# Packing the work behind the scan steps of a merged MoE, recurrence and binarised FFN program

### Which function is being tuned?

```python
def step(state, inp):
    xb_t, xd_t = inp
    state = jnp.tanh(state @ A.T + xb_t)
    out = state @ C.T + xd_t
    return (state, out)
final_state, outs = jax.lax.scan(step, state0, (xB, xD))
y = _layernorm(out_seq + x, ln_w, ln_b)
h = jax.nn.gelu(jnp.einsum('bth,fh->btf', y, W1) + b1, approximate=False)
y = y + jnp.einsum('btf,hf->bth', h, W2) + b2
...
# routed FFN: 8 experts of 128 -> 256 -> 128, every expert computed, top 2 weighted
h_mid = jax.nn.gelu(jnp.einsum('th,ehf->etf', x, moe_w1))
expert_out = jnp.einsum('etf,efh->eth', h_mid, moe_w2)
```

### What was edited?

The slots are no longer proportional to assumed times. From the first piece on, each step of the scan takes one piece (runs of whole up products, and the first down tiles of a group, share one slot), `pause` leaves a few steps without a piece, and once the list is through the remaining steps of the group have none. Some pieces change places: the mix product comes behind expert 1's up products, `p_turn2` and what follows one expert later, the q/k/v products lie between the down tiles of expert 6, and the router product is in the dense part. `last_orders` and, on VectorE, `last_but_one` and `last` are plans of their own for groups 6 and 7. In them "z" of group 6 runs inside the scan of group 7, and no longer behind the scan. ScalarE's places follow the new slots.

```diff
@@ -605,7 +605,8 @@
         up, down, turn = [bank(f"up{i}") for i in range(2)], bank("down"), bank("turn")
         post_misc, pre_misc = bank("post_misc"), bank("pre_misc")
         RING = [up[0], up[1], down]
-        FIRST = {"a": 0, "r": FC, "z": 2 * FC}
+        FIRST = {"a": 0, "r": FC, "z": 2 * FC, ("r", GROUPS - 2): 3 * FC, ("z", GROUPS - 2): 4 * FC, ("r", GROUPS - 1): 0,
+                 ("z", GROUPS - 1): FC}
         W1 = {"a": S["bin1"], "r": S["mlp1"], "z": S["bin1"]}
         W2 = {"a": S["bin2"], "r": S["mlp2"], "z": S["bin2"]}
...
@@ -647,11 +648,11 @@
 
         def misc(k, g):
 
-            return pre_misc if k in ("a", "p") or (k, g) == ("z", GROUPS - 2) else post_misc
+            return pre_misc if k in ("a", "p") or (k, g) in (("z", GROUPS - 3), ("z", GROUPS - 2)) else post_misc
 
         def up_bank(k, g, c):
 
-            return (post_misc, scan[1])[c % 2] if (k, g) == ("a", 0) else RING[(FIRST[k] + c) % 3]
+            return (post_misc, scan[1])[c % 2] if (k, g) == ("a", 0) else RING[(FIRST.get((k, g), FIRST[k]) + c) % 3]
 
...
@@ -1046,23 +1055,55 @@
                     if real(g + 2):
                         k_statistics("a", g + 2, grp(g + 2))
                         k_norm("a", g + 2, grp(g + 2))
-                    if real(g + 1):
-                        v_update_bin("a", g + 1)
-                        k_statistics("p", g + 1, grp(g + 1))
-                        k_norm("p", g + 1, grp(g + 1))
+                    logits_and_scores(g + 2)
+                    v_update_bin("a", g + 1)
+                    k_statistics("p", g + 1, grp(g + 1))
+                    k_norm("p", g + 1, grp(g + 1))
                     if real(g - 1):
                         v_update_mlp(g - 1)
                         k_statistics("z", g - 1, grp(g - 1))
-                    if real(g + 1):
-                        v_nT("p", g + 1)
+                    v_nT("p", g + 1)
                     if real(g - 1):
                         k_norm("z", g - 1, grp(g - 1))
                     if real(g - 2):
                         v_update_bin("z", g - 2)
+                    if real(g + 3):
+                        v_weights(g + 3)
+
+                def last_but_one(g):
+
+                    v_nT("a", g + 1)
+                    v_nT("z", g - 2)
+                    v_mix(g - 1)
+                    k_norm("r", g - 1, mixed)
+                    v_update_bin("a", g + 1)
+                    v_nT("r", g - 1)
+                    k_statistics("p", g + 1, grp(g + 1))
+                    v_resid(g - 1)
+                    k_norm("p", g + 1, grp(g + 1))
+                    v_nT("p", g + 1)
+                    v_update_mlp(g - 1)
+                    k_statistics("z", g - 1, grp(g - 1))
+                    k_norm("z", g - 1, grp(g - 1))
+                    v_update_bin("z", g - 2)
+
+                def last(g):
+
+                    v_nT("z", g - 2)
+                    v_mix(g - 1)
+                    k_norm("r", g - 1, mixed)
+                    v_update_bin("z", g - 2)
+                    v_nT("r", g - 1)
+                    v_resid(g - 1)
+                    v_update_mlp(g - 1)
+                    k_statistics("z", g - 1, grp(g - 1))
+                    k_norm("z", g - 1, grp(g - 1))
+                    v_nT("z", g - 1)
+                    v_update_bin("z", g - 1)
 
                 for half in state:
-                    last = dve.memset(half[:, :], 0.0)
-                last.then_inc(s_zero, 1)
+                    zeroed = dve.memset(half[:, :], 0.0)
+                zeroed.then_inc(s_zero, 1)
                 dve.memset(scores[:, :, :, :], MASKED)
                 dve.drain()
                 v_stats(0)
...
@@ -1192,8 +1234,9 @@
                 elif k == "p":
                     pe.wait_ge(k_x["a"], ONE + g + 1)
                 elif k == "z":
-                    pe.wait_ge(k_x["z"], ONE + (g if g != GROUPS - 2 else 0))
-                    pe.wait_ge(k_nT["p"], ONE + clip(g + 2))
+                    pe.wait_ge(k_x["z"], ONE + g)
+                    if misc(k, g) is pre_misc:
+                        pe.wait_ge(k_nT["p"], ONE + GROUPS)
                 turn_tiles(xn[k][g % 2], k_turn[k], misc(k, g))
 
             def ring_free(pe, k, g, c, before):
@@ -1236,7 +1279,7 @@
             def k_down_tile(pe, k, g, s):
                 if s == 0:
                     pe.wait_ge(k_h[k], ONE + FC * (g + 1))
-                    if k == "z" and g < GROUPS - 2:
+                    if k == "z" and misc(k, g) is post_misc and g < GROUPS - 1:
                         pe.wait_ge(k_x["r"], ONE + g + 2)
                 for c in range(FC):
                     ins = nc.tensor.matmul(misc(k, g)[:, s * 128:(s + 1) * 128], hidden[k][c][:, s * 128:(s + 1) * 128],
@@ -1258,6 +1301,7 @@
                     pe.wait_ge(s_tanh, ONE + 128 * (g + 1))
                     pe.wait_ge(k_nT["z"], ONE + clip(g if g < GROUPS - 1 else g - 1))
                     pe.wait_ge(k_x["z"], ONE + clip(g - 1))
+                    pe.wait_ge(k_x["r"], ONE + g)
                     pe.wait_ge(k_h["a"], ONE + FC)
                 for s in (2 * part, 2 * part + 1):
...
@@ -1268,28 +1312,24 @@
                 if part:
                     ins.then_inc(s_out, 1)
 
-            NS = {up_whole: 900, k_up_whole: 900, up_half: 480, down_tile: 500, k_turn_tiles: 1000, p_turn1: 1000, p_turn2: 1000, p_turn3: 1000,
-                  p_qkv: 740, p_proj: 1000, p_router: 500, k_up_half: 480, k_down_tile: 1000, input_product: 900,
-                  mix_tiles: 1000}
-
             def between(e, m, f, j, g):
 
                 out_ = []
-                if e == 2 and real(j):
+                if e == 3 and real(j):
                     out_ += [(p_turn2, (j,))]
-                if e == 3 and real(j):
+                if e == 4 and real(j):
                     out_ += [(p_proj, (j,))]
-                if e == 3 and real(g - 1):
+                if e == 4 and real(g - 1):
                     out_ += [(k_turn_tiles, ("r", g - 1))]
-                if e == 4 and real(f):
+                if e == 5 and real(f):
                     out_ += [(p_turn1, (f,))]
-                if e == 4 and g >= 0 and real(g + 1):
+                if e == 5 and g >= 0 and real(g + 1):
                     out_ += [(k_turn_tiles, ("a", g + 1))]
-                if e == 5 and real(f):
+                if e == 6 and real(f) and not (real(m) and g >= 0):
                     out_ += [(p_qkv, (f, s)) for s in range(NB)]
-                if e == 6 and real(j):
+                if e == 7 and real(j):
                     out_ += [(p_turn3, (j,))]
-                if e == 7 and real(j):
+                if e == 7 and real(j) and g < 0:
                     out_ += [(p_router, (j,))]
                 return out_
 
@@ -1303,54 +1343,90 @@
                     order += [(down_tile, (m, 0, s)) for s in range(NB)]
                 if real(g - 2) and g - 2 != GROUPS - 2:
                     order += [(k_turn_tiles, ("z", g - 2))]
-                if real(g - 1):
-                    order += [(mix_tiles, (g - 1, i)) for i in range(2)]
                 for e in range(EXPERTS):
                     if e:
                         order += ups(e + 1)
+                    if e == 1 and real(g - 1):
+                        order += [(mix_tiles, (g - 1, i)) for i in range(2)]
                     if real(m) and e:
-                        order += [(down_tile, (m, e, s)) for s in range(NB)]
+                        for s in range(NB):
+                            order += [(down_tile, (m, e, s))]
+                            if e == 6 and g >= 0 and real(m + 2):
+                                order += [(p_qkv, (m + 2, s))]
                     order += between(e, m, m + 2, m + 1, g)
                 return order
 
+            def k_ups(k, i, before, cs):
+                return [(k_up_half, (k, i, c, half, before)) for c in cs for half in range(2)]
+
+            def k_run(k, i, before, cs):
+                return [(k_up_whole, (k, i, c, before)) for c in cs]
...
+
+            def k_downs(k, i, part):
+                return [(k_down_tile, (k, i, s)) for s in part]
+
             def dense_order(g):
 
-                a, r, z = (k if real(i) else None for k, i in (("a", g + 1), ("r", g - 1), ("z", g - 2)))
-                ups = lambda k, i, before, cs: [(k_up_half, (k, i, c, half, before)) for c in cs for half in range(2)
-                                                if k]
-                wholes = lambda k, i, before, cs: [(k_up_whole, (k, i, c, before)) for c in cs if k]
-                downs = lambda k, i, part: [(k_down_tile, (k, i, s)) for s in part if k]
-                ra, rr = ("a", g + 1) if a else None, ("r", g - 1)
-                order = wholes(a, g + 1, None, range(3))
-                order += ups(a, g + 1, None, (3,))
-                order += ups(r, g - 1, ra, (0, 1))
-                order += downs(a, g + 1, range(NB))
```

(164 more changed lines are left out.)

### What does the profiler show before the change?

How to read it: one execution, slowest core, us unless ns; L and a number is a source line. 1 busy time by engine, 2 the same in 40 slices (tenths; PEclk the granted TensorE clock), 3 DMA queues, 4 the chain that set the end, 5 groups by cost and what they waited for, 6 DMA issues and landing times.

```text
span 2300.1 us, 36406 instructions
## 1 busy us (share of the span) xinstructions
PE 1856.1 (81%) x13438; PEld 1328.0 (58%) x13438; DVE 1010.4 (44%) x3005; ACT 830.5 (36%) x2192; POOL 193.5 (8%) x314
## 2 busy tenths in 40 slices
PE   2889995848688596758788998999989999978776
PEld 1666674536474474726655655666666666645555
DVE  3666654866777767645522223223232221121102
ACT  1444443546556464413333223233242222322222
POOL 1212201000010000021101001010000000000000
PEclk8999996979789697859986558577595555765557
DMA  5000000000000000000000000000000000000000
GB/s 151 1 1 1 0 1 1 2 1 3 2 2 2 1 2 2 2 0 1 1 1 1 1 0 1 0 1 5 1 5 1 1 5 0 1 5 1 5 0 14
DMA packets 12015, 13.06 MB, mean 6 GB/s; under 512 B 1649, under 2 KB 10641, under 8 KB 11281
## 3 DMA queue, kind: packets, MB, share of 16 engines
q1 hardware_dynamic: 11840, 10.77, 1.8%
HBM read 8.67 MB, written 2.10 MB: 5 GB/s over the span
## 4 chain that ended last, share of the span: by engine, by line
issue 53%; POOL 3%; POOLq 2%; PE 0%; DVE 0%; ACT 0%; ACTq 0%; SPq 0%; DVEq 0%
POOL m_pairs L706 1%; POOLq L673 1%; POOL m_root_p L716 0%; POOL m_roots L697 0%; POOL m_root_r L716 0%; POOLq L715 0%; POOL m_root_a L716 0%; POOL m_root_z L716 0%; PE m_post_misc L1242 0%; PE m_down L1231 0%; PE m_up L1231 0%; POOLq L688 0%; POOL m_roots L690 0%; POOLq L686 0%; POOLq L684 0%
## 5 line engine op out<-in xcount | busy, mean ns | idle before, releaser
L1514 ACT ACTIVATE m_state<-m_scan 32x4 f32<-32x4 f32 x1024 | 166.3, 162 | 776.8 <-PE m_scan L1369 776.0
L1369 PEld LDWEIGHTS m_scan<-m_state,rnnA 128*32 128x32 f32 x2048 | 173.4, 131 | 375.3 <-issue 191.8
L1369 PE MATMUL m_scan<-m_state,rnnA 128*32 128x4 f32 x2048 | 262.0, 198 | 107.4 <-ACT m_state L1514 107.4
L882 DVE SCALAR_TENSOR_TENSOR x_all<-m_down,m_weight,x_all 128x128 f32<-128x128 f32 x256 | 71.9, 343 | 447.6 <-PE m_down L1180 447.6
L1180 PE MATMUL m_down<-moe,m_hT 128*128 128x128 f32 x1024 | 242.2, 390 | 4.8 <-ACT m_hT L1460 3.7
L1180 PEld LDWEIGHTS m_down<-moe,m_hT 128*128 128x128 f32 x1024 | 193.9, 272 | 14.0 <-ACT m_hT L1460 5.7
L1170 PE MATMUL m_up<-m_x2T,moe 128*128 128x256 f32 x384 | 189.8, 606 | 5.0 <-ACT m_hT L1460 5.0
L2157 DVE TENSOR_TENSOR att_big<-at_ring,att_big 128x512 f16<-128x512 f32 x192 | 123.9, 685 | 49.0 <-ACT att_big L1839 48.2
L286 PEld LDWEIGHTS f_down<-moe,f_hT 128*128 128x128 f32 x1024 | 125.6, 195 | 27.9 <-issue 26.5
L1839 ACT ACTIVATE att_big<-at_ring 128x512 f16<-128x512 f32 x192 | 111.4, 596 | 66.1 <-PE at_ring L1972 64.0
L277 PE MATMUL f_up<-f_x2T,moe 128*128 128x512 f32 x256 | 123.6, 608 | 5.8 <-ACT f_hT L193 5.8
(11 more groups left out here) (330 smaller groups left out, 3217.5 us busy)
## 6 DMA issues: line engine op xcount, KB each, us to landing
x_all<-in_x SPq DMA_DIRECT2D x4, 512.0 KB, 6.0
moe<-in_moe SPq DMA_DIRECT2D x2, 1024.0 KB, 6.0
out<-x_all SPq DMA_DIRECT2D x8, 256.0 KB, 2.3
bin<-in_bin SPq DMA_DIRECT2D x2, 256.0 KB, 7.4
mlp<-in_mlp SPq DMA_DIRECT2D x2, 256.0 KB, 5.9
att_big<-in_att_wq SPq DMA_DIRECT2D x1, 512.0 KB, 10.0
att_big<-in_att_wk SPq DMA_DIRECT2D x1, 512.0 KB, 12.0
att_big<-in_att_wv SPq DMA_DIRECT2D x1, 512.0 KB, 13.9
```

What stands on the lines that cost most here:

```text
L1369: nc.tensor.matmul(scan[b][0:STATE, NB * t:NB * (t + 1)], rnnA[:, :], last, start=False, stop=(t == 127), skip_group_check=True).then_inc( ...
L1514: nc.scalar.activation(state[b][0:STATE, NB * t:NB * (t + 1)], scan[b][0:STATE, NB * t:NB * (t + 1)], ACT.Tanh).then_inc(s_tanh, 1)
```

### How long did it take before?

| what | value |
|---|---|
| time, median of 3 runs | 2315.91 us |
| the profiled execution's own time | 2301.93 us |
| its span in the trace | 2300.1 us |
| granted TensorE clock, mean | 0.745 |
| TensorE busy | 1856.1 us (81%) |
| VectorE busy | 1010.4 us (44%) |
| ScalarE busy | 830.5 us (36%) |
| GpSimd busy | 193.5 us (8%) |
| tanh of the scan, x1024 | first starts at 1137.3 us, last at 2249.1 us |

### What was predicted before the run?

The scan was taken as pieces plus bare steps, with only the clock able to change. Groups 6, 7 and tail give 46 us (228 instead of 274), the first six groups 4 us: 2266 us, between 2190 and 2315.

### Faster or slower?

New time over old: 0.9596, so faster.

| | before | after |
|---|---|---|
| median of 4 runs | 2319.11 us (2312.71 to 2328.74) | 2226.03 us (2225.44 to 2227.27) |
| ratio, 95% interval | | 0.9596, 0.956 to 0.9632 |
| profiled execution, its span | 2301.93, 2300.1 us | 2225.97, 2224.2 us |
| first tanh of the scan | 1137.3 us | 1130.5 us |
| scan, first to last tanh | 1111.8 us | 1048.8 us |

A forecast was written before the change was run, and what follows sets the result against it.

The forecast's parts named there:

- The time of a step: In the scan: a group costs its pieces plus bare steps; packing moves some 28 bare steps, removes hardly any.
- The first six groups: Groups 0 to 5 of the scan: 4 us shorter in all, the idle end lowering the next burst's clock.
- Groups 6 and 7: Last two scan groups, packed and partly at full clock: 96 and 94 us, from 118 and 105.3 us.
- The tail: Behind the scan: 51 us loses the 13 us of one FFN, leaving 38 us.
- The strongest way to the other side: First six groups: half clock through the dense part, some 8 us each lost; 2345 us; slower had 0.09.

### Why the direction was right and the split was not

**The main cause.** The kernel is 93 us faster (2319.11 to 2226.03 us) because TensorE's pieces in the scan, packed into consecutive steps, run for more of their time at the full clock of 2.4 GHz. Of the 76 us between the two profiled executions 63 are in the scan. Its steps that carry a piece took 834 us instead of 899 us, 309 of them at full clock instead of 213, and the bare steps, which carry none, 215 instead of 213 us. Full-clock time in the scan rose from about 272 to 347 us, half-clock time fell from about 840 to 702 us, while the wait of bare steps for the tanh stayed (107.4 and 106.1 us). With packing alone put into the old kernel, one line, it took 2250.32 us against 2313.39 us; with packing alone taken out of the new kernel, 2304.11 us. The rest of the change (order of pieces, plans for the last two groups) is worth 9 us without packing and, by medians of different sessions, 24 us with it (34 by the ratios to the kernel before). That packing is the cause is shown; what makes the chip raise the clock in one packed stretch and not in another is not.

**The time of a step.** The forecast said that a group costs its pieces plus its bare steps, and that packing only moves the latter. It holds: a full group has 28 bare steps before and 30 after (28 were forecast), and all bare steps together took 213 and 215 us.

**The first six groups: the step that failed.** The forecast took the first six groups of 128 scan steps "as 4 us shorter in all". They went from 890.1 to 842.9 us, 47 us. It had read the clock of groups as settled by their kind of work, half in the expert part (the routed FFN's pieces, first in a group) and full in the dense part (the binarised FFNs' and the MLP's, behind them), and had charged the bare end against the gain. Two groups contradict that, and the profile before already told of one: group 4, 165.2 us at 0.56, had its dense part at half clock, with 33 bare steps strewn over the group, and packed it takes 145.2 us at 0.66; spread again in the new kernel it took 169.3 us at 0.55. Group 0 takes 104.4 us at 0.84, not 121.9 at 0.76. With the spread put back in all groups the kernel took 2304 us, with it in groups 6 and 7 alone 2249 us: packing the first six gives 55 us. Bare steps strewn into the expert part alone put group 0 at 139.2 us; strewn into the dense part alone they put group 4 at 165.0 us. Groups 2 and 3 did not follow: with bare steps in the dense part they took 140 us each, 10 to 12 us less than packed, so packing is not the fastest placement in each group.

**Groups 6 and 7.** The forecast was 96 and 94 us; measured 103.9 and 102.0 us, at 0.63 and 0.65 of the clock. The mechanism is there (spread again, the kernel took 23 us more, both groups at 0.53), but each term was 8 us too low. For group 6 it stood midway between all pieces at full clock (80 us) and all at half (107 us). The upper end was itself 8 us too low, as spread again, at 0.53, the group took 115.6 us. A mean of 0.63 is 27 of 104 us at full clock: of the 57 us of its steps with a piece, 36 were still at half. Its 92 bare steps took 47 us, at 0.52 us each, where 43 were forecast.

**The tail,** what is left behind the last tanh. Forecast 38 us, for 13 us of an FFN moved away; measured 44.8 us, from 51.0. Before, that FFN ran while VectorE and GpSimd computed the norm of the MLP's input, and the clock was at 1.00 when the MLP's turn came. TensorE in the tail before:

```profile
2267.96 0.60 PE L1105 MATMUL m_post_misc<-ident,m_xn_r 128*128 128x128 f32 x4
2270.65 1.13 PE L1231 MATMUL m_up<-m_nT_r,mlp 128*128 128x256 f32 x4 [2.09 <-DVE m_nT_r L920]
```

and after, where the MLP's input is waited for and its turn comes at half clock:

```profile
2190.50 1.11 PE L1147 MATMUL m_post_misc<-ident,m_xn_r 128*128 128x128 f32 x4 [4.76 <-DVE m_xn_r L912]
...
2192.52 3.78 PE L1274 MATMUL m_up<-m_nT_r,mlp 128*128 128x256 f32 x8 [0.91 <-DVE m_nT_r L927]
```

The four transposes took 1.11 us where they had taken 0.60 us, behind a wait of 4.76 us. They start 11.2 us behind the last tanh instead of 18.8, which is 8 of the FFN's 13 us, and from there to the end it takes 33.7 instead of 32.2 us. The FFN had hidden the norm, and its removal laid the norm open.

**Ahead of the scan.** 7 us came from an earlier first tanh (1137.3 to 1130.5 us), which the forecast had no term for. That it belongs to the new order is likely, not shown. With the spread put back and the order kept the scan began at 1129.0 us, and with packing alone at 1136.3 us; but of six kernels with the new order and the same program ahead of the scan, five began it between 1127.5 and 1130.5 us and one, with bare steps strewn into the expert part, at 1136.0 us.

**The strongest way to the other side** was that every group would start at half clock and stay there through its dense part, 2345 us. The first half is partly so: the bare ends run at half clock. But packed dense parts came up each time in the profile after (group 4's, 1787 to 1803 us, at 1.00).

**The sum.** The forecast 2266 us has too little from the first six groups (4 for 47 us) and too much from the last two and the tail (46 for 22 us); nothing was given for the start (7 us). The two errors have opposite signs, and the range, 2190 to 2315 us, held 2226 us by its width rather than by its split. The profiled executions lie 76 us apart and the medians 93 us, because the profiled execution of before was 17 us under its median.

The Trainium skill, "TensorE: Matmul & The Clock Gate", "What's actually happening", says that the throttled state is the default and that activity releases it. The direction agrees with the kernel with its pieces spread again, where groups 6 and 7 went back to 0.53 from 0.63 and 0.65. The table under "Why this matters for your kernels", on the same page of the Trainium skill, advises to keep TensorE busy continuously and without idle gaps between bursts, and by that advice a stretch without gaps should be at full clock. In the packed kernel one was busy for 76.00 of 76.00 us and stayed at 0.50: the measurement decides.

### What carries over to other kernels?

When small work is threaded through a serial chain, put it into consecutive steps and leave the steps that have none together, rather than spreading it evenly: here that one line is worth 63 us of 2313. Read the granted clock by stretch before costing a stretch of matmuls, and compare stretches of the same work that got different clocks, as their difference is what a reordering can win or lose. Before moving work out of a serial tail, look at what it was hiding there.

### What did the runs show of the hardware?

A TensorE that the profile shows as busy did not always get the full clock. In the packed expert part of group 2, in the kernel after, it was busy without a gap for 76 us and kept half clock; 13 us later, 27 us of dense work, busy for 26.50 us, had the full one:

```profile
1394.00:1470.00 76.00, 76.00 (x283) 50.87 (x283) 20.84 (x70) 15.93 (x68) 2.41 (x4) 0.50 0.00 1
...
1483.00:1510.00 27.00, 26.50 (x170) 18.22 (x168) 10.78 (x36) 12.18 (x50) 2.41 (x4) 1.00 0.00 1
```

The same pieces in the same order can also get different clocks. Groups 6 and 7 of three kernels in which their program is the same took 206.0 us (the kernel after, at 0.63 and 0.65), 194.4 us (bare steps strewn into the expert part of earlier groups, at 0.73 and 0.65) and 222.6 us (into the dense part, at 0.58 in both). The kernel after varied by 2 us over 4 runs of one session, the variants of its slots by 15 to 25 us. A difference of under 20 us between such variants says little; the 78 us between packed and spread does.
